# Reordering the tail of a two-stage convolution kernel: statistics split over two engines, bias by a one-row product

**Trace summary.** The page is one execution under the profiler, slowest core; times in us unless marked ns, Lnnn a source line. Parts: engine busy times, 40 slices in busy tenths (PEclk is TensorE's granted clock), DMA queues, the critical chain, the costliest instruction groups (busy, mean ns, idle before and its releaser), DMA issues.

```text
span 133.4 us, 4353 instructions
## 1 busy us (share of the span) xinstructions
PE 111.5 (84%) x1996; PEld 85.0 (64%) x1996; DVE 62.1 (47%) x156; ACT 33.8 (25%) x84; POOL 16.0 (12%) x12
## 2 busy tenths in 40 slices
PE   7779499799789999999986999977898978466870
PEld 7425332374479988898876888876897634155650
DVE  0002998559990224162699500000015889735672
ACT  3002005528996111011000110303011000608610
POOL 8931980000000000000000000000000002120000
PEclk9999958999999999999999999999999999955555
DMA  4999999700019999200990000000000000000457
GB/s 121 333 394 415 448 418 315 301 13 0 2 22 390 426 433 417 91 5 0 318 386 13 5 5 5 5 0 5 5 5 5 0 0 0 0 0 0 171 196 262
DMA packets 5233, 19.77 MB, mean 148 GB/s; under 512 B 720, under 2 KB 1264, under 8 KB 3936
## 3 DMA queue, kind: packets, MB, share of 16 engines
q1 hardware_dynamic: 4880, 19.35, 37.6%
q10 hardware_dynamic: 336, 0.16, 0.4%
HBM read 17.41 MB, written 2.10 MB: 146 GB/s over the span
## 4 chain that ended last, share of the span: by engine, by line
PE 59%; DVE 19%; issue 8%; DMA 6%; SPq 3%; ACT 2%; POOL 1%; DVEq 1%; POOLq 0%
PE ps L775 22%; PE ps L744 6%; PE ps L730 6%; DMA nat<-x_turned 6%; PE ps L648 6%; PE ps L721 5%; DVE arena L284 5%; PE ps L784 4%; PE ps L706 4%; DVE nat L603 3%; SPq L292 3%; PE ps L693 2%; DVE x L428 2%; DVE arena L278 2%; PE ps L805 1%
## 5 line engine op out<-in xcount | busy, mean ns | idle before, releaser
L775 PE MATMUL ps<-x,toep 64*64 64x112 f32 (+4 forms) x720 | 18.4, 255 | 2.6 <-issue 2.1
L775 PEld LDWEIGHTS ps<-x,toep 64*64 64x64 f32 x720 | 17.3, 132 | 3.7 <-issue 3.2
L329 POOL TENSOR_TENSOR gn<-gn,half 128x5 f32<-128x5 f32 (+1 forms) x2 | 2.0, 1013 | 97.5 <-DVE gn L551 97.5
L775 PE MATMUL ps<-x,arena 64*64 64x112 f32 (+4 forms) x432 | 11.3, 256 | 2.7 <-issue 2.7
L775 PEld LDWEIGHTS ps<-x,arena 64*64 64x64 f32 x432 | 10.4, 132 | 3.6 <-issue 3.6
L648 PE MATMUL ps<-const-float32-0.0 128*128 128x128 f32 x52 | 11.9, 358 | 0.0
L519 DVE COPY x<-ps 128x384 f32<-128x384 f32 x1 | 0.6, 557 | 23.7 <-PE ps L775 23.7
L428 DVE TENSOR_TENSOR x<-x,nat 128x512 f32<-128x512 f32 x4 | 5.5, 1404 | 11.4 <-DMA nat<-x_turned 11.4
L648 PEld LDWEIGHTS ps<-const-float32-0.0 128*128 128x128 f32 x52 | 9.3, 239 | 2.2 <-issue 1.9
L693 PE MATMUL ps<-coef,toep 116*128 116x288 f32 x32 | 9.1, 421 | 1.6 <-DVE arena L284 1.6
L379 ACT COPY x<-ps 128x512 f32<-128x512 f32 x6 | 3.2, 589 | 26.6 <-PE ps L775 26.6
(11 more groups left out here) (113 smaller groups left out, 149.4 us busy)
## 6 DMA issues: line engine op xcount, KB each, us to landing
toep<-w_toep SPq DMA_DIRECT2D x5, 1152.0 KB, 11.1
arena<-w_toep SPq DMA_DIRECT2D x3, 1152.0 KB, 9.0
x<-x_pix SPq DMA_DIRECT2D x8, 256.0 KB, 5.4
xadd<-x_rows SPq DMA_DIRECT2D x1, 2048.0 KB, 16.0
out<-nat SPq DMA_DIRECT2D x8, 256.0 KB, 2.0
nat<-x_turned SPq DMA_DIRECT2D x2, 512.0 KB, 7.9
toep<-c_ops SPq DMA_DIRECT2D x1, 1024.0 KB, 10.8
toep<-c_project SPq DMA_DIRECT2D x1, 512.0 KB, 8.8
```

The source lines that it names most:

```text
L775: last = mm(o.rearrange("p (b g) -> p b g", b=B)[:, :, g0:g1], taps(2 * t + j)[rows, 64 * (DELTA - d):64 * (DELTA - d) + 64], x1v[rows, 2 ...
```

**Starting point.**

| | before |
|---|---|
| time, median of 3 runs | 134.72 us (133.71 to 134.72) |
| profiled execution | 135.16 us, its span 133.4 us |
| busy PE / DVE / ACT / POOL | 111.5 / 62.1 / 33.8 / 16.0 us |
| granted TensorE clock, mean | 0.923 |
| granted clock, 101 to 113 us | 1.00 |
| granted clock, 117 us to the end | 0.50 |
| busy DVE, 104 to 108 us | 4.00 of 4.00 us |
| last output on VectorE ends | 130.9 us |

**Reference program.**

```python
y = conv(x, dw_w, 17x17 depthwise, pad 8)
y = einsum('oc,nchw->nohw', pw_w, y)
mean = y.mean(axis=(1, 2, 3)); var = ((y - mean) ** 2).mean(axis=(1, 2, 3))   # per sample
y = (y - mean) * rsqrt(var + 1e-5) * gamma + beta
y = gelu(y)
s = y.mean(axis=(2, 3))
h = silu(s @ fc1_w.T + fc1_b)          # 8 hidden units
g = sigmoid(h @ fc2_w.T + fc2_b)
return x + y * g
```

**Patch.**

- Samples 1, 3, 5 and 6 get their statistics on ScalarE: a copy pass with a sum, a multiplication by -1/512, and a square pass with that shift and a sum; `gather` scales the results into the place of the others.
- `transposed` runs further ahead of `stat`. The second group has one VectorE statistic, placed after the first group's `affine`.
- The bias of the first gate layer is added by a one-row product into the same PSUM columns, and its weights are scaled by 1/1024 once ahead of the tail, so `hidden` is gone. `hidden_tanh` and `silu` read PSUM.
- In the pair loop, `gates` comes first, then an output, then the next `silu`, then the other output. Before the loop stand `silu(0)` and then `affine(1)`.
- The gate products alternate between two banks, and wait for the tanh two pairs back.
- Filler products: 3 instead of 6 at the start, none after that.

```diff
@@ -181,11 +181,13 @@
         net2 = sb("net2", [32, 3 * TAPS2 + 1])
         w2, b1 = net2[:, 0:3 * TAPS2].rearrange("p (j k) -> p j k", j=3), net2[:, 3 * TAPS2:]
         gmean = sb("gmean", [P, P])[:, :]
-        tail = sb("tail", [P, 3 * P + HID + 4])
+        tail = sb("tail", [P, 3 * P + HID + 4 + HID])
         wr, pw, fc2 = tail[:, 0:P], tail[:, P:2 * P], tail[0:HID, 2 * P:3 * P]
         fc1 = tail[:, 3 * P:3 * P + HID]
         gamma, beta, fc2b = (tail[:, 3 * P + HID + i:3 * P + HID + i + 1] for i in range(3))
-        fc1b = tail[0:HID, 3 * P + HID + 3:]
+        fc1b = tail[0:1, 3 * P + HID + 4:]
+        one = tail[0:1, 3 * P + HID + 3:3 * P + HID + 4]
+        fc1s = sb("fc1s", [P, HID])[:, :]
         center = sb("center", [P, B4])
         hid = sb("hid", [32, B])
         par = sb("par", [TAPS2, 3, B])
...
@@ -261,7 +264,10 @@
         PAIRS = B // 2
         STAT_OF = [slice(0, 5), slice(5, 8)]
         STAT_BANK = [6, 7]
-        HIDDEN_BANK, GATE_BANK, FILL_BANK = 0, 7, 1
+        ON_ACT = [1, 3, 5, 6]
+        DVE_STATS = [sum(b not in ON_ACT for b in range(s.stop)) for s in STAT_OF]
+        ACT_STATS = [sum(b in ON_ACT for b in range(s.stop)) for s in STAT_OF]
+        HIDDEN_BANK, GATE_BANKS = 0, [1, 2]
 
         def pair_banks(i):
             return (6, 0, 4)[i % 3]
...
@@ -382,6 +388,20 @@
             act.wait_ge(ch_done, STEPS_T)
             nc.scalar.copy(dw[:, :, 15], ps[:, 0, 0:NBG]).then_inc(dw_act, 1)
 
+            def moments_of(i, b):
+
+                junk = nat[:, 512 * b:512 * b + 512]
+                act.wait_ge(y_psum, b + 1)
+                nc.scalar.activation(junk, ps[:, Y_BANK[b], :], ACT.Copy, accum_out=moments[:, i, 0:1]).then_inc(y_sum, 1)
+                act.wait_ge(y_sum, i + 1)
+                nc.scalar.mul(moments[:, i, 2:3], moments[:, i, 0:1], -1.0 / HPIX).then_inc(y_shift, 1)
+                act.wait_ge(y_shift, i + 1)
+                nc.scalar.activation(junk, ps[:, Y_BANK[b], :], ACT.Square, bias=moments[:, i, 2:3],
+                                     accum_out=moments[:, i, 1:2]).then_inc(y_square, 1)
+
+            for i, b in enumerate(ON_ACT):
+                moments_of(i, b)
+
             def gelu(b):
                 act.wait_ge(affine_ready, 1 if b < STAT_OF[0].stop else 2)
                 nc.scalar.activation(y[:, b, :], ps[:, Y_BANK[b], :], ACT.Gelu, bias=gn[:, 6, b:b + 1],
...
@@ -390,14 +410,14 @@
 
             def hidden_tanh(k):
                 s = slice(2 * k, 2 * k + 2)
-                act.wait_ge(fc1_ready, k + 1)
-                nc.scalar.activation(se[0:HID, 1, s], se[0:HID, 0, s], ACT.Tanh, scale=0.5).then_inc(fc1_tanh, 1)
+                act.wait_ge(fc1_psum, k + 1)
+                nc.scalar.activation(se[0:HID, 1, s], ps[0:HID, HIDDEN_BANK, s], ACT.Tanh, scale=0.5).then_inc(fc1_tanh, 1)
 
             def gates_tanh(k):
                 b0, b1 = 2 * k, 2 * k + 2
                 act.wait_ge(bias_ready, 1)
                 act.wait_ge(fc2_psum, k + 1)
-                nc.scalar.activation(se[:, 2, b0:b1], ps[:, GATE_BANK, 32 + b0:32 + b1], ACT.Tanh, bias=bhalf[:],
+                nc.scalar.activation(se[:, 2, b0:b1], ps[:, GATE_BANKS[k % 2], b0:b1], ACT.Tanh, bias=bhalf[:],
                                      scale=0.25).then_inc(gate_tanh, 1)
 
             for b in range(B):
...
@@ -511,6 +531,9 @@
             add_mixed(B4 - 1, 1, 0, FEW)
             add_mixed(B4 - 1, 1, FEW, CH)
 
+            dve.wait_ge(in_tail, 16 * len(TAIL))
+            ts(bhalf[:], fc2b, 0.5, None, ALU.mult).then_inc(bias_ready, 1)
+            ts(fc1s, fc1, 1.0 / PIX, None, ALU.mult).then_inc(bias_ready, 1)
             for b in range(B):
                 dve.wait_ge(x1_ready, B4 + 1)
                 nc.vector.transpose(x1t[:, b, :, :], x1v[:, :, b, :].rearrange("p c g -> p g c")).then_inc(x1t_ready, 1)
...
@@ -530,10 +553,14 @@
                 nc.vector.bn_stats(st[:, b, :], ps[:, Y_BANK[b], :]).then_inc(y_stat, 1)
 
             def gather(p):
-                dve.wait_ge(y_stat, STAT_OF[p].stop)
+                dve.wait_ge(y_stat, DVE_STATS[p])
                 for b in range(STAT_OF[p].start, STAT_OF[p].stop):
-                    last = nc.vector.bn_aggr(mv[:, b, :], st[:, b, :])
-                last.then_inc(gm_in, 1)
+                    if b not in ON_ACT:
+                        last = nc.vector.bn_aggr(mv[:, b, :], st[:, b, :])
+                i0, i1 = (0, ACT_STATS[0]) if p == 0 else (ACT_STATS[0], ACT_STATS[1])
+                took = mv[:, 1:4:2, :] if p == 0 else mv[:, 5:7, :]
+                dve.wait_ge(y_square, ACT_STATS[p])
+                ts(took, moments[:, i0:i1, 0:2], 1.0 / HPIX, None, ALU.mult).then_inc(gm_in, 1)
 
             def spread(p):
 
...
@@ -557,42 +584,30 @@
                 link(tt(gn[:, 5, s], gn[:, 5, s], gn[:, 3, s], ALU.mult))
                 ts(gn[:, 6, s], gn[:, 5, s], beta, None, ALU.add).then_inc(affine_ready, 1)
 
-            dve.wait_ge(in_tail, 16 * len(TAIL))
-            ts(bhalf[:], fc2b, 0.5, None, ALU.mult).then_inc(bias_ready, 1)
             transposed(0)
             transposed(1)
+            transposed(2)
             stat(0)
-            transposed(2)
-            stat(1)
             transposed(3)
             stat(2)
             transposed(4)
-            stat(3)
+            transposed(5)
             stat(4)
             gather(0)
-            transposed(5)
+            transposed(6)
             spread(0)
-            transposed(6)
+            transposed(7)
             variance(0)
-            stat(5)
-            transposed(7)
             affine(0)
-            stat(6)
             stat(7)
             gather(1)
             spread(1)
             variance(1)
 
-
-            def hidden(k):
-                b0, b1 = 2 * k, 2 * k + 2
-                dve.wait_ge(fc1_psum, k + 1)
-                ts(se[0:HID, 0, b0:b1], ps[0:HID, HIDDEN_BANK, b0:b1], 1.0 / PIX, fc1b, ALU.mult, ALU.add).then_inc(fc1_ready, 1)
-
             def silu(k):
                 s = slice(2 * k, 2 * k + 2)
                 dve.wait_ge(fc1_tanh, k + 1)
-                stt(se[0:HID, 1, s], se[0:HID, 1, s], 1.0, se[0:HID, 0, s], ALU.add, ALU.mult).then_inc(hid2_ready, 1)
+                stt(se[0:HID, 1, s], se[0:HID, 1, s], 1.0, ps[0:HID, HIDDEN_BANK, s], ALU.add, ALU.mult).then_inc(hid2_ready, 1)
 
             def gates(k):
                 s = slice(2 * k, 2 * k + 2)
...
@@ -603,17 +618,12 @@
                 stt(y[:, b, :], y[:, b, :], se[:, 3, b:b + 1], x1t[:, b, :, :].rearrange("p g x -> p (g x)"), ALU.mult, ALU.add).then_inc(out_ready, 1)
 
             dve.wait_ge(x1t_ready, B)
-            hidden(0)
+            silu(0)
             affine(1)
-            silu(0)
             for k in range(PAIRS):
+                gates(k)
+                output(2 * k)
                 if k < PAIRS - 1:
-                    hidden(k + 1)
-                gates(k)
-                if k == PAIRS - 2:
-                    silu(k + 1)
-                output(2 * k)
-                if k < PAIRS - 2:
                     silu(k + 1)
                 output(2 * k + 1)
 
...
@@ -795,44 +805,34 @@
 
 
             def fc1_product(k):
-                b0, b1 = 2 * k, 2 * k + 2
-                pe.wait_ge(gelu_done, b1)
-                mm(ps[0:HID, HIDDEN_BANK, b0:b1], fc1, ysum[:, b0:b1], start=True, stop=True).then_inc(fc1_psum, 1)
+                s = slice(2 * k, 2 * k + 2)
+                pe.wait_ge(gelu_done, s.stop)
+                mm(ps[0:HID, HIDDEN_BANK, s], fc1b, one.to_broadcast([1, 2]), start=True, stop=False)
+                mm(ps[0:HID, HIDDEN_BANK, s], fc1s, ysum[:, s], start=False, stop=True).then_inc(fc1_psum, 1)
 
             def fc2_product(k):
-                b0, b1 = 2 * k, 2 * k + 2
+                s = slice(2 * k, 2 * k + 2)
                 pe.wait_ge(hid2_ready, k + 1)
-                mm(ps[:, GATE_BANK, 32 + b0:32 + b1], fc2, se[0:HID, 1, b0:b1], start=True, stop=True).then_inc(fc2_psum, 1)
-
+                mm(ps[:, GATE_BANKS[k % 2], s], fc2, se[0:HID, 1, s], start=True, stop=True).then_inc(fc2_psum, 1)
 
             pe.wait_ge(dw_act, 6)
-            fill(6, 5)
+            fill(3, 5)
             for b in range(6):
                 pointwise(b)
-                if b == 4:
-                    group_mean(0)
-                if b < 5:
-                    fill(2, Y_BANK[b + 1])
+            group_mean(0)
+            pointwise(6)
             group_var(0)
-            pointwise(6)
             pe.wait_ge(ve_ready, 1)
             pointwise(7)
             pe.wait_ge(gelu_done, 1)
             group_mean(1)
             group_var(1)
-            pe.wait_ge(gelu_done, 3)
-            fill(3, FILL_BANK)
-            fc1_product(0)
+            pe.wait_ge(bias_ready, 2)
             for k in range(PAIRS):
-                if k == 0:
-                    pe.wait_ge(ve_ready, 2)
-                else:
-                    pe.wait_ge(gate_tanh, k)
+                fc1_product(k)
```

(18 more changed lines are left out.)

**After the run.** Faster: a run takes 2.9% less time than it did.

The changed kernel takes 130.46 us (median of 4 executions, 129.57 to 130.98) against 134.25 us before. The ratio is 0.971, 95% interval 0.963 to 0.979: faster by 2.9%. A repeat gave 0.961 (0.954 to 0.968). Executions of one kernel fall into faster and slower ones: every time given is the median of all of them, and a ratio compares the faster ones of both kernels alone.

The account below looks back on a forecast made before the run. The prediction took the last 32 us to be bound by a chain hopping between engines, VectorE full first. Gains of 4.8 and 1.0 us, less 0.3 for the clock, gave 129.2 us, range 127.6 to 131.8.

Parts of the forecast that it names:

- 4.8 us gained by the first output: Tail up to the first output: earlier statistics, fillers and bias step gone; output near 117.4 instead of 122.23 us.
- 1.0 us in the later pairs: Pair loop: each later pair loses its bias step and filler; the last was already short, so only 1 us more.
- 0.3 us for the clock: TensorE's clock: without fillers it may fall sooner, so 0.3 us is taken off the 5.8 us gain.
- a ring: Pair loop, each later pair's cycle: without its bias step and filler, 2.7 us becomes about 2.1 us.
- The step that failed: Before the first Gelu: VectorE is full; moving samples 1 and 3 saves 1.4 us, and the Gelu starts 1.6 us earlier.
- a second term: Ahead of the first hidden tanh: with three fillers and scale and bias step gone, it starts near 115.9 instead of 119.84.
- 2.0 us a sample: Statistics on ScalarE: two passes of about 0.77 us, with a read and tiny step between, about 2.0 us in all.
- the eight products: Channel products on TensorE, 0.86 us each: without fillers, expected to carry the clock to about 112 us.
- The way to slower that was named: Clock halves after the channel products; eight sample products at 1.7 us delay everything 5 us: 136.3 us; slower's chance 0.02.

**Why the prediction came out as it did.**

The kernel was forecast at 129.2 us, 127.6 to 131.8, from 134.72. It took 130.46 us, and the kernel before 134.25 us beside it. The forecast was a sum: 4.8 us gained by the first output, 1.0 us in the later pairs, less 0.3 us for the clock, so 5.5 us. The tail, from the last copy of the depthwise result on VectorE to the last output's end, shrank from 29.48 to 24.09 us, so by 5.4 us: 4.37 us at the first output and 1.02 us behind it. That the sums agree so closely is in part luck, as the terms below show.

**The main cause is the gate network's side, and within it the filler products on TensorE.** With the changed gate network alone, the tail was 25.66 us; that is 3.8 of 5.4 us, or 3.5 us without the 0.3 us that a later fall of the clock gave that execution. With nothing but the gate network's ten fillers taken out of the kernel before it was 26.88 us, 2.6 of the 5.4; with them put back into the changed kernel it grew by 2.2 us, 2.0 us of it behind the point where the fillers begin. They stood ahead of a product that both ScalarE and VectorE waited for, and ran at half clock: in the kernel before three of them took 1.63 us, between the second group's variance product and the first product of the gate network.

```profile
117.73 1.63 PE L648 MATMUL ps<-const-float32-0.0 128*128 128x128 f32 x6
```

**The order pays once the fillers are gone.** The forecast had the affine step out of the first silu's way, and the first output at 117.4 us; it came at 117.62, and counted from the last copy at 16.44 us where 16.0 was forecast. Swapping silu and affine back in the changed kernel cost 1.14 us, the wait for the power on GpSimd and the affine step. What the bias product gave by itself was not tried; with the reordering of the pair loop it lies in the 1.2 us between the kernel before without gate fillers (26.88) and the changed gate network alone (25.66), which is 1.5 us gained by the first output, 0.3 us of it the clock's, less 0.3 us lost in the later pairs.

**The later pairs: the right number, partly by luck.** Forecast: a ring of 2.1 instead of 2.7 us by the loss of its bias step and filler, the last pair as short as before, 1.0 us in all. Measured: first output's start to last output's end 7.65 instead of 8.67 us, so 1.0 us, but made of other parts. The distances of the pairs' first outputs went from 2.72, 3.03 and 1.51 us to 2.05, 2.10 and 2.09. Taking out the fillers alone gave 1.33 us and left the last distance at 1.51 us. The changed kernel has the last silu behind an output instead of ahead of both, and loses 0.6 us in the last pair, which the forecast didn't see.

**The step that failed: what sets the pace among the channel products.** The prediction said VectorE was full and credited the split of the statistics with all that VectorE saves; it gave the fillers between the products no part in it. TensorE was just as full (4.00 of 4.00 us from 104 to 108 us), one product and two fillers every 1.31 us. The first Gelu was forecast 1.6 us earlier. Counted from the last copy it came 0.13 us earlier with the split alone and those fillers left in, 0.29 us earlier with the fillers gone and all statistics on VectorE, and 1.16 us earlier with both changes. Split and filler removal each free an engine, and only both together move the first Gelu. Nor did a wait vanish: VectorE had waited 0.61 us for a product ahead of the group's last statistic, and with both changes it waited 0.63 us there. For the second group the split alone brought the variance product 0.92 us earlier, and the whole change 1.95 us, where the prediction counted 1.6 and another 1.4 us. The forecast for the whole stood because the change does both, and because a second term was too small: of the 3.9 us forecast up to the first hidden tanh only 0.9 us was left for the gate fillers and the bias step ahead of it, and from the variance product to the tanh the time fell by 1.67 us (2.55 to 0.88).

The changed kernel with all statistics on VectorE, in a TensorE order that suits it, had a tail of 26.45 us, so in the new kernel the split is worth 2.4 us. Of these, 0.87 us is VectorE's wait for the last channel product, which ran at half clock there.

**The size of ScalarE's statistics.** They were priced at the Gelu's 0.77 us a pass, 2.0 us a sample. The passes took 0.60 and 0.69 us with 0.20 us between, and one sample 1.73 us. The slip was harmless, as VectorE's last statistic of the first group ended later than ScalarE's. The Trainium skill, ScalarE: Activation LUTs, section What ACT_TABLE_LOAD costs, prices an activation by its operands: 186 ns plus 0.833 ns for each element of a row, and some 93 ns for each per-partition pointer. An estimate worked out from these figures gives 613 ns for the copy, 706 ns for the square with its bias and 799 ns for the Gelu with scale and bias; this trace, with 0.60, 0.69 and 0.77 to 0.78 us, agrees within 0.03 us.

**The clock.** The prediction expected the eight products to carry the full clock to about 112 us without fillers. It held to 114.7 us (116.3 us before); in a second trace of the same kernel it fell 1.7 us later, counted from the last copy, and the tail was 0.3 us shorter. So the 0.3 us taken off for the clock was not lost. The way to slower that was named is real: in the changed kernel with all statistics on VectorE and TensorE's order left as changed, where TensorE idles 1.87 us ahead of a product, the clock was down 9.0 us after the last copy, products took 2.08 instead of 1.1 us, and the kernel was slower than before (1.027, 1.007 to 1.046). The 136.3 us named for it is, counted from 129.2, 5 us for the products and some 2 us more that no row priced; that kernel took 137.61 us, and TensorE's order had a part in it. That the split keeps the clock up by keeping the products close together is inferred and was not tried by itself. A gap alone doesn't bring the clock down: the kernel before idles 1.27 us ahead of its first mean product and kept the full clock for 6.0 us more, while with all statistics on VectorE and no fillers among the products it fell 1.7 us after the same gap.

```profile
110.32 0.39 PE L789 MATMUL ps<-mv,gmean 128*128 128x5 f32 x2 [1.27 <-DVE mv L535]
```

The Trainium skill, TensorE: Matmul & The Clock Gate, section Part 1: The HAM clock gate, says that the gate follows how busy the engine has been lately and that its watch isn't aligned with a kernel's start, so that the moment differs from run to run, in its example by 500 ns either way. The traces agree that the moment differs, and by more: the falls lay 13.5 and 15.2 us after the last copy in two traces of one kernel.

**The 1.3 us between 129.2 and 130.46.** The medians moved by 3.8 us, 1.7 us less than the sum of 5.5. The gap to the forecast time is smaller only because the kernel before measured 134.25 and not 134.72 us beside it: from 134.25 the sum gives 128.75 us. In the tail the change gave 5.4 us, so some 1.6 us lie ahead of it or in the spread of the executions, where no term of the sum was. The last copy started between 100.55 and 103.67 us in eleven traces of code that is nearly the same up to there. The two ends of that range had the clock's early dip at different places (1.00 and 0.83 granted between 20 and 40 us), but traces with the dip at the same place also lie 1.6 us apart (102.04 and 103.67 us), so the cause stays open. The ratio of the repeat, 0.961, is 5.2 us.

**What to carry to other kernels.**

A filler that keeps TensorE's clock up is a load like any other: look whether the product behind it is what the other engines wait for, and whether the clock is at half there anyway. Where two engines are both full in a stage, taking work from one shows nothing until the other is relieved too, so look at every engine's busy time in the window before crediting one. When work moves between engines, an in-order neighbour's order has to move with it: the same TensorE order was right for the split statistics, and without the split it put the first Gelu 4.8 us later, two channel products at half clock included. And where a loop is reordered, look at its last round by itself: here the new order made the last pair 0.6 us longer.

**What the runs showed of the hardware.**

- The clock can fall in the middle of a string of dense products. With all statistics on VectorE and no fillers among the channel products it fell within a gap of 1.87 us in one kernel, and 1.7 us after a gap of 1.27 us in another, where it came back to full 3.4 us later. A gap of 1.27 us in the kernel before, which has the fillers, left the clock at full for 6.0 us more.
- The same three fillers took 0.93 us at full clock and 1.63 us at half; products of 128x512 took 1.1 us and 2.08 us.
- The place of an early dip of the clock moves from one execution to the next, and the start of a stage some 75 us later moves too, by up to 3 us. That the one makes the other was not tried, and traces with the dip at the same place still lie 1.6 us apart.
